# The first product of a layer's shared expert in plain fp32, with its router's columns beside it

## The diff under test

The first `w1` unit of the shared expert is no longer split. TensorE multiplies `xnT[:, 0]` (a plain fp32 copy of one 128 x 128 tile) with the load slot itself, in plain fp32. The router's 16 columns are put behind the 1365 of the shared expert's four `w1` units by GpSimd (plain in the first, as hi and lo in the other three), so that the router's separate matmuls go. The row sums of `W_out` move from one reduction on VectorE to four activations on ScalarE. The variance of the last layernorm is taken by a Square with an accumulator on ScalarE instead of statistics on VectorE. The router's ranks take two comparisons less one operation, and the router moves behind the second `w1` unit of expert 1; the product `h` of the shared expert moves behind all four. Half of the last graph product moves behind the first transposes of the attention. The first load of expert 1 now waits for the plain unit on TensorE.

```diff
-    w1_raw = [c(f"w1_raw{k}", [P, F1]) for k in range(KT)]
+    w1_whole = c("w1_whole", [P, even(F1) + E1])
+    w1_raw = [w1_whole[:, 0:F1]] + [c(f"w1_raw{k}", [P, F1]) for k in range(1, KT)]
...
+    def parts_of(g):
+
+        return g
...  (SyncE)
                 for k in range(KT):
-                    sp.wait_ge(lo_ready, unit_w1(e - 1, k) + 1)
+                    if isinstance(e, int) and e == 1 and k == 0:
+                        sp.wait_ge(used, 1)
+                    else:
+                        sp.wait_ge(lo_ready, parts_of(unit_w1(e - 1, k)))
                     load_up(w1_raw, ld_up[0], one(w1, e - 1), k)
...  (GpSimd)
             clear_pads(range(4))
+            pool.wait_ge(ld_small, 16)
+            pg.memset(w1_whole[:, F1:even(F1)], 0.0).then_inc(gate_parts, 1)
+            pg.tensor_copy(w1_whole[:, GATE], gate1_w[:, 0]).then_inc(gate_parts, 1)
+            for k in range(1, KT):
+                hi, lo = s_hi[pair_of_w1(0, k)][:, GATE], s_lo[pair_of_w1(0, k)][:, GATE]
+                pg.tensor_copy(hi, gate1_w[:, k]).then_inc(gate_parts, 1)
+                pool.wait_ge(gate_parts, 2 * k + 1)
+                pg.tensor_tensor(lo, gate1_w[:, k], hi.bitcast(F32), ALU.subtract).then_inc(gate_parts, 1)
...  (ScalarE)
-            hi_w1(0, 0)
+            act.wait_ge(ld_wout, 16)
+            for k in range(KT):
+                if k > 1:
+                    act.wait_ge(wout_sum_ready, k - 1)
+                a.activation((xn, gnn)[k % 2][:], wout_sb[:, k, 2:2 + D], ACT.Copy, accum_out=wout_sum[:, k]).then_inc(wout_sum_ready, 1)
             hi_w1(0, 1)
...
+            act.wait_ge(xnT_ps, 5)
+            a.copy(xnT[:, 0], half_tiles(3, 0)[:, 0]).then_inc(xnT_ready, 1)
+            for b in range(2):
+                act.wait_ge(xnT_ps, 5 + b)
+                a.copy(xT_hi[:, HALF_T[b]], half_tiles(3, b)).then_inc(x_hi_ready, 1)
+            act.wait_ge(xn_ready, 6)
+            act.wait_ge(x1_total_ready, 1)
+            a.activation(xn[:], x3[:], ACT.Square, scale=D ** -0.5, accum_out=x3_squares).then_inc(squares_ready, 1)
...
-            for b in range(2):
-                act.wait_ge(xnT_ps, 5 + b)
-                a.copy(xT_hi[:, HALF_T[b]], half_tiles(3, b)).then_inc(x_hi_ready, 1)
             act.wait_ge(v_ps, 2)
             act.wait_ge(gnn1_ps, 1)
-            act.wait_ge(x_lo_ready, 2)
-            a.copy(xnT[:].rearrange("p (b t) n -> p b t n", b=2), both_halves(3)).then_inc(xnT_ready, 1)
...  (VectorE)
-            dve.wait_ge(ld_wout, 16)
-            v.tensor_reduce(wout_sum, wout_sb[:, :, 2:2 + D], AX_X, ALU.add).then_inc(wout_sum_ready, 1)
+            keep_diagonal(1)
             dve.wait_ge(x2_ready, 2)
             dve.wait_ge(ld_l1_rows, 16)
             then(v.tensor_tensor(x1[:], x2[:], bout_all[:], ALU.add))
-            lo_w1(0, 0)
-            keep_diagonal(1)
             negative_q(1)
...
-            dve.wait_ge(xn_ready, 6)
-            halves_variance([x3[:, half] for half in HALF])
+            dve.wait_ge(squares_ready, 1)
+            v.tensor_scalar(var_eps[:], x3_squares, LN_EPS, None, ALU.add).then_inc(var_ready, 1)
             lo_w1(0, 3)
...
             def router_max():
-                dve.wait_ge(gate1_ps, 1)
+                dve.wait_ge(used, unit_w1(0, KT - 1) + 1)
...
-                v.tensor_tensor(rank_t[0][:], other, own, ALU.is_gt)
-                then(v.tensor_tensor(rank_t[1][:], other, own, ALU.is_equal))
-                then(v.tensor_tensor(rank_t[1][:], rank_t[1][:], below16[:], ALU.mult))
-                then(v.tensor_tensor(rank_t[0][:], rank_t[0][:], rank_t[1][:], ALU.add))
+                then(v.tensor_tensor(rank_t[0][:], other, own, ALU.subtract))
+                then(v.scalar_tensor_tensor(rank_t[1][:], rank_t[0][:], 0.0, below16[:], ALU.is_ge, ALU.mult))
+                then(v.scalar_tensor_tensor(rank_t[0][:], rank_t[0][:], 0.0, rank_t[1][:], ALU.is_gt, ALU.max))
...
             lo_w2(0, 3)
-            router()
 
             def body(e, kind, carries):
                 for k in range(KT):
-                    if k == KT // 2 and isinstance(e, int) and e == 1:
-                        gated(0, kind, carries)
                     lo_w1(e, k)
-                if not (isinstance(e, int) and e == 1):
-                    gated(e - 1, kind, carries)
+                    if k == 1 and isinstance(e, int) and e == 1:
+                        router()
+                gated(e - 1, kind, carries)
...  (TensorE)
             attend(1)
-            diffused(range(3, KT))
+            diffused(range(3, KT), HALF[0])
...
             transpose_mix(0)
+            diffused(range(3, KT), HALF[1]).then_inc(gnn1_ps, 1)
             pe.wait_ge(ld_wout, 16)
...
-            pe.wait_ge(x_hi_ready, 1)
-            for k in range(KT):
+            pe.wait_ge(gate_parts, 2 * KT)
+            pe.wait_ge(ld_up[0][0], 16)
+            pe.wait_ge(xnT_ready, 5)
+            for c0, n in CHUNK:
+                n = n + 1 + E1 if c0 + n == F1 else n
+                last = mm(bank(c0 // D)[:, 0:n], xnT[:, 0], w1_whole[:, c0:c0 + n], start=True, stop=False)
+            last.then_inc(used, 1)
+            for k in range(1, KT):
                 up_w1(0, k)
-                if k == 1:
-
-                    pe.wait_ge(xnT_ready, 5)
-                    for j in range(KT):
-                        last = mm(bank(7)[:, 0:E1], xnT[:, j], gate1_w[:, j], start=(j == 0), stop=(j == KT - 1))
-                    last.then_inc(gate1_ps, 1)
...
                 up_w1(e, 1)
-                transpose_h(e - 1, 0, kind)
-                up_w1(e, 2)
+                if isinstance(e, int) and e == 1:
+                    up_w1(e, 2)
+                    transpose_h(e - 1, 0, kind)
+                else:
+                    transpose_h(e - 1, 0, kind)
+                    up_w1(e, 2)
```

More of the change, by code:

```diff
@@ L193, in gps_kernel @@
     sums = d("sums", [P, 8])
-    x1_sum, unit_sum, mean2, x1_total, minus_mean3 = sums[:, 0:1], sums[:, 1:4], sums[:, 4:5], sums[:, 5:6], sums[:, 6:7]
+    sums_first, x1_sum, unit_sum, mean2 = sums[:, 0:2], sums[:, 0:1], sums[:, 2:5], sums[:, 5:6]
+    x1_total, minus_mean3, x3_squares = sums[:, 1:2], sums[:, 6:7], sums[:, 7:8]
     logits1 = d("logits1", [P, E1])
@@ L263, in gps_kernel @@
     mix_halves = [ps[:, i, HALF[0]].rearrange("p (t n) -> p t n", t=KT // 2) for i in (0, 7)]
-    mean2_ps = ps[:, 5, 0:1]
+    mean2_ps = ps[:, 5, 0:2]
+    GATE = slice(even(F1), even(F1) + E1)
+    gate1_out = ps[:, 2, even(F1) - 2 * D:even(F1) - 2 * D + E1]
     def both_halves(i):
@@ L311, in gps_kernel @@
     ld_gnn_b, scaled_poly_ready, zT_ps, zT_ready = sem("ld_gnn_b"), sem("scaled_poly_ready"), sem("zT_ps"), sem("zT_ready")
-    x1_ready, x1_total_ready = sem("x1_ready"), sem("x1_total_ready")
+    x1_ready, x1_total_ready, squares_ready, gate_parts = (sem(n) for n in ("x1_ready", "x1_total_ready", "squares_ready", "gate_parts"))
     wout_sum_ready = sem("wout_sum_ready")
@@ L315, in gps_kernel @@
     x_hi_ready, x_lo_ready = sem("x_hi_ready"), sem("x_lo_ready")
-    gate1_ps, negmax1_ready, exp1_ready, weights_ready = sem("gate1_ps"), sem("negmax1_ready"), sem("exp1_ready"), sem("weights_ready")
+    negmax1_ready, exp1_ready, weights_ready = sem("negmax1_ready"), sem("exp1_ready"), sem("weights_ready")
     hi_ready, lo_ready, used, pads = sem("hi_ready"), sem("lo_ready"), sem("used"), sem("pads")
@@ L434, in load_up @@
             def load_up(raw, landed, w, k):
-                sp.dma_start(raw[k][:], w[P * k:P * k + P, :]).then_inc(landed[k], 16)
+                sp.dma_start(raw[k][:, 0:F1], w[P * k:P * k + P, :]).then_inc(landed[k], 16)
             def load_down(e, u, kind):
@@ L452, in next_w2 @@
                 for k in range(KT):
-                    sp.wait_ge(lo_ready, unit_w2(e - 1, k) + 1)
+                    sp.wait_ge(lo_ready, parts_of(unit_w2(e - 1, k)))
                     load_up(w2_raw, ld_up[1], one(w2, e - 1), k)
@@ L457, in next_w3 @@
                 for u in range(W3_UNITS):
-                    sp.wait_ge(lo_ready, unit_w3(e - 1, u) + 1)
+                    sp.wait_ge(lo_ready, parts_of(unit_w3(e - 1, u)))
                     load_down(e, u, kind)
@@ L677, in _ @@
             act.wait_ge(x1_ready, 1)
-            a.activation(neg_q[:], x1[:], ACT.Copy, accum_out=x1_total).then_inc(x1_total_ready, 1)
+            act.wait_ge(wout_sum_ready, KT)
+            a.activation(xn[:], x1[:], ACT.Copy, accum_out=x1_total).then_inc(x1_total_ready, 1)
+            act.wait_ge(xnT_ps, 5)
[6 more added lines that the diff above has]
+            a.activation(xn[:], x3[:], ACT.Square, scale=D ** -0.5, accum_out=x3_squares).then_inc(squares_ready, 1)
             act.wait_ge(q_ps, 2)
@@ L859, in lo_up @@
             def lo_up(g, pair, raw):
-                dve.wait_ge(hi_ready, g + 1)
+                dve.wait_ge(hi_ready, parts_of(g))
```

(47 more changed lines are left out.)

## The computation

```
xn = layernorm(x)
x  = x + relu(sum_i diff_w[i] * adj^i (xn @ W + b)) + attention(xn) @ W_out + b_out
xn = layernorm(x)
gate = xn @ gate_w + routing_bias            # 128 x 16
weights = softmax over the 4 largest of gate, 0 elsewhere
swiglu(x, w1, w2, w3) = (a * sigmoid(a) * (x @ w2)) @ w3,   a = x @ w1
x = x + swiglu(xn, sw1, sw2, sw3)            # the shared expert
for e in range(16):
    x = x + swiglu(xn, w1[e], w2[e], w3[e]) * weights[:, e]
```

## The kernel as it stood

| what | value |
|---|---|
| median of 3 runs | 539.53 us (539.36 to 540.14) |
| the profiled execution | 539.64 us |
| its span | 537.9 us |
| TensorE busy, of the span | 97% |
| VectorE busy | 79% |
| ScalarE busy | 62% |
| 105.0 to 131.5 us: TensorE, VectorE, ScalarE busy | 23.51, 17.25, 13.29 us of 26.50 |
| the same stretch, DMA | share 1.02, 414 GB/s |
| 131.5 to 160.0 us: TensorE, VectorE, ScalarE busy | 27.95, 28.05, 22.73 us of 28.50 |
| the same stretch, DMA | share 0.95, 347 GB/s |
| 160.0 to 500.0 us: TensorE busy, DMA | 340.00 us of 340.00, 362 GB/s |

### Profiler output for the unedited kernel

The page is one execution under the profiler, slowest core; times in us unless marked ns, Lnnn a source line. Parts: engine busy times, 40 slices in busy tenths (PEclk is TensorE's granted clock), DMA queues, the critical chain, the costliest instruction groups (busy, mean ns, idle before and its releaser), DMA issues.

```text
span 537.9 us, 7561 instructions
## 1 busy us (share of the span) xinstructions
PE 523.7 (97%) x2674; PEld 406.8 (76%) x2674; DVE 427.3 (79%) x427; ACT 334.9 (62%) x313; POOL 7.5 (1%) x32
## 2 busy tenths in 40 slices
PE   8999899998999999999999999999999999999997
PEld 4665344465878888888888888888888888888885
DVE  6724510267999989899898999989899998989795
ACT  1101100146787778687777878777787877778573
POOL 2000000000100000000000000000000000000000
PEclk9988999999999999999999999999999999999999
DMA  8999999999999999999989999999999999999331
GB/s 339 423 420 422 421 421 421 422 407 416 399 287 418 410 374 327 355 396 339 401 294 372 361 365 376 344 356 329 377 357 362 338 344 403 329 373 347 117 108 68
DMA packets 36745, 190.11 MB, mean 353 GB/s; under 512 B 4059, under 2 KB 4187, under 8 KB 31221
## 3 DMA queue, kind: packets, MB, share of 16 engines
q1 hardware_dynamic: 36528, 189.70, 91.5%
q10 hardware_dynamic: 196, 0.14, 0.1%
HBM read 189.56 MB, written 0.26 MB: 353 GB/s over the span
## 4 chain that ended last, share of the span: by engine, by line
PE 82%; DMA 8%; DVE 7%; issue 1%; ACT 1%; POOL 0%; SPq 0%; DVEq 0%; POOLq 0%
PE ps L1533 29%; PE ps L1571 23%; PE ps L1537 14%; DMA w_set<-in_w 5%; PE ps L1555 4%; DVE s_lo L862 3%; DMA w_raw<-in_sw 2%; PE ps L1192 2%; PE ps L1356 1%; PE ps L1254 1%; DVE s_lo L874 1%; PE ps L1244 1%; PE ps L1373 1%; PE ps L1185 1%; PE ps L1258 1%
## 5 line engine op out<-in xcount | busy, mean ns | idle before, releaser
L862 DVE TENSOR_TENSOR s_lo<-w_raw,s_hi 128x1365 fp32r<-128x1365 f32 x136 | 209.1, 1578 | 13.4 <-ACT s_hi L635 13.0
L635 ACT CAST s_hi<-w_raw 128x1365 fp32r<-128x1365 f32 x136 | 180.5, 1337 | 28.8 <-PE ps L1537 13.2
L1533 PE MATMUL ps<-s_hi,xT_hi 128*128 128x512 f32 (+1 forms) x408 | 153.8, 377 | 0.4 <-DVE s_lo L862 0.2
L1533 PE MATMUL ps<-s_lo,xT_hi 128*128 128x512 f32 (+1 forms) x408 | 149.7, 369 | 0.0
L1537 PE MATMUL ps<-s_hi,xT_lo 128*128 128x512 f32 (+1 forms) x408 | 106.6, 369 | 0.0
L874 DVE TENSOR_TENSOR s_lo<-w_raw,s_hi 128x1536 fp32r<-128x1536 f32 x68 | 105.8, 1578 | 0.0
L647 ACT CAST s_hi<-w_raw 128x1536 fp32r<-128x1536 f32 x68 | 90.8, 1343 | 22.4 <-PE ps L1537 18.3
L1533 PEld LDWEIGHTS ps<-s_hi,xT_hi 128*128 128x128 f32 x408 | 76.6, 188 | 17.4 <-issue 0.9
L1533 PEld LDWEIGHTS ps<-s_lo,xT_hi 128*128 128x128 f32 x408 | 77.0, 189 | 12.5
L1537 PEld LDWEIGHTS ps<-s_hi,xT_lo 128*128 128x128 f32 x408 | 72.6, 189 | 6.0
L1571 PE MATMUL ps<-s_hi,hT_hi 128*128 128x512 f32 (+1 forms) x182 | 73.7, 405 | 0.2 <-DVE hT_lo L1069 0.2
(11 more groups left out here) (239 smaller groups left out, 298.3 us busy)
## 6 DMA issues: line engine op xcount, KB each, us to landing
w_raw<-in_w SPq DMA_DIRECT2D x128, 682.5 KB, 6.4
w_raw<-in_w SPq DMA_DIRECT2D x51, 768.0 KB, 6.2
w_set<-in_w SPq DMA_DIRECT2D x32, 1024.0 KB, 25.1
w_raw<-in_w SPq DMA_DIRECT2D x12, 512.0 KB, 6.4
w_raw<-in_sw SPq DMA_DIRECT2D x8, 682.5 KB, 15.8
wk_sb<-in_wk SPq DMA_DIRECT2D x2, 1024.0 KB, 16.9
wq_sb<-in_wq SPq DMA_DIRECT2D x2, 1024.0 KB, 19.0
gcn_sb<-in_gcn_w SPq DMA_DIRECT2D x2, 1024.0 KB, 13.1
```

The lines of the kernel that those rows point to most:

```text
L635: a.copy(s_hi[pair][:, 0:F1], raw[:]).then_inc(hi_ready, 1)
L862: v.tensor_tensor(s_lo[pair][:, 0:F1], raw[:], s_hi[pair][:, 0:F1].bitcast(F32), ALU.subtract).then_inc(lo_ready, 1)
L1533: mm(bank(i + c0 // D)[:, 0:even(n)], xT_hi[:, k], w[:, c0:c0 + even(n)], start=(k == 0 and w is hi), stop=False)
```

## Expected

Bounds: the attention's chain up to 131 us, VectorE from 131 to 160 us, TensorE busy without a gap after. Gains of 2.1 us and 0.7 us sum to 2.8 us, giving 536.7 us, between 535.6 and 538.0.

## Measured

Change in run time: -0.23%.

| | before | changed |
|---|---|---|
| median of 21 runs each | 539.95 us | 538.69 us |
| ratio, 95% interval | | 0.9977, 0.9969 to 0.9985 |
| the profiled execution | 539.64 us | 540.21 us |
| its span | 537.9 us | 538.5 us |

The kernel is 1.26 us faster, clear of the noise, and 2.0 us slower than forecast; the range did not hold it. Of the 2.0 us, 0.4 us is the starting point: the forecast was taken off the 539.53 us that three runs of the kernel before had given.

What follows compares the result with a forecast made beforehand.

Steps and rivals of the forecast that it cites:

- the attention's chain: Up to 131 us: taking two VectorE operations out removes nearly all of TensorE's 1.84 us wait; 2.1 us with the split graph product.
- The second stretch: From 131 to 160 us, where VectorE is busy 28.05 of 28.50 us and the limit: 0.7 us gained.
- Whatever brings it there sooner should stay gained: From 160 us on TensorE is busy without a gap, so time won before that point is kept to the end.
- The rival: Expert 1's first load, about ten us later, holds all loads; if the queue runs empty, about 541.5 us; chance of slower 0.05.

## Afterwards

### Why the prediction was right in direction and missed the size

The changed kernel took 538.69 us where 539.95 us had been, 1.26 us less; 2.8 us less was forecast. That sum had 2.1 us from the attention's chain, 0.7 us from the stretch behind it up to 160 us, and nothing from the rest.

**The main cause of the gain is an order, not the plain unit.** The prediction said that two VectorE operations held the attention's chain, a reduction of 2.29 us and a subtraction of 1.58 us. Only the second did. It waited 0.88 us for a weight load that landed at 117.7 us and for its cast, then worked for 1.58 us, and the copy of the diagonal stood behind it in VectorE's program. The kernel before with that one subtraction moved behind the attention, still split and with the reduction still on VectorE, copied the diagonal at 118.31 us in place of 120.65 us. It took 538.31 us against 539.97 us: 1.66 us less, where the whole change gave 1.26 us, or 1.82 us where two pairs of tiles kept their places, as told below. The changed kernel with the reduction back on VectorE took 538.62 us, no more than without.

**The attention's chain: the mechanism held for the subtraction, the size was 1.6 us for 2.1.** From the mean of layer 0's result to `x3`, the sum that the last layernorm takes, the kernel before took 25.02 us. Four runs with the changed kernel's attention (one of them with the reduction back on VectorE) took 23.41 to 23.44 us, 1.6 us less. Not all of TensorE's wait of 1.84 us ahead of the queries' product, which should go nearly whole, is gone: 0.26 to 0.29 us are left in them, since the queries' exponential now waits behind a cast of the next load on ScalarE. In the profiled execution of the changed kernel itself, late by 1.5 us, that load had landed in time, and the chain took 22.86 us. The mean itself came 0.24 to 0.45 us earlier in the four runs than in the trace before; the change merges two small matmuls ahead of it, but no run tried that alone.

**The second stretch: the step that failed first.** The forecast counted 0.7 us there: VectorE lost 1.5 us of work, against 0.6 us of waiting for the router's columns and 0.8 us of TensorE waiting for `h`, the shared expert's product. These three leave 0.1 us, not 0.7, and the wait had the wrong size. VectorE waited 1.31 us, since the columns ride with the last `w1` unit, and TensorE then waited 0.89 us for `h`. From `x3` to expert 1's transposes it took 45.41 us before and 45.39 us after: nothing was gained. With the router's maximum one subtraction later, and ScalarE's exponential moved to match, both waits vanished, the stretch took 44.00 us, and the kernel 537.24 us. So the work taken off VectorE was worth 1.4 us and was spent on one wait; TensorE's wait for `h` was no cost of its own but came of it.

The plain unit was costed nearly rightly. Its matmuls took 2.56 us for 1382 columns where 2.4 us had been counted and a split unit takes 1.88 us. The Trainium skill's page "FP8 and Floating Point Precision", section TensorE Precision Notes, has true fp32 as four passes through the array. Against the three products of a split unit this trace agrees in kind: 512 plain columns take 0.90 us, by the 3.60 us of four such products, and 512 columns of a split unit 0.70 us, by its 1.88 us for 1365.

**"Whatever brings it there sooner should stay gained": the step that failed second.** From expert 1's transposes to the last expert's, with the same matmuls and TensorE busy without a gap, it took 348.66 us before and 349.27 us after. The longer first load slot moves two of the six pairs of `s_hi` and `s_lo` tiles, which TensorE reads, by 64 bytes. The kernel before with the longer slot alone took 540.52 us against 539.80 us, with 349.29 us for that stretch. The changed kernel with the pairs where they were took 537.98 us, with 348.65 us for it. So the move gives back 0.6 to 0.7 us, a cost that the forecast put at nothing.

The sum by what was measured: 1.6 us won in the chain and 0.2 us ahead of it, nothing behind it, 0.6 us given back in the loop, makes 1.2 us; timed were 1.26 us. The sum leaves out the end behind the last expert's transposes, which is 0.5 to 0.9 us shorter in the trace of the kernel before than in the others, so it can't be trusted more closely than that.

**The rival did not come, but it was near.** The fear was that the loads, held by the plain unit, would let their queue run empty. The first load of expert 1 was issued at 133.42 us in place of 120.76 us, and in the profiled execution of the changed kernel the transfers did thin out behind it. The rows of windows, first of the kernel before, then of the changed one (the last two numbers are the DMA share and GB/s):

```profile
133.00:139.00 6.00, 6.00 (x34) 5.26 (x33) 5.90 (x8) 3.83 (x4) 1.81 (x1) 1.00 1.02 411
133.00:139.00 6.00, 6.00 (x30) 5.09 (x29) 4.77 (x5) 3.77 (x4) 1.81 (x1) 1.00 0.84 264
```

TensorE, VectorE and ScalarE waited for no load from 131 to 176 us, and from 131.5 to 160 us the core moved 377 GB/s on the mean, 347 GB/s before. In the run with the pairs put back, where that load was issued at 132.04 us, the share from 133 to 139 us was 1.03. So the queue bore a delay of 11.3 us without a gap and one of 12.7 us with one, and neither cost time: from `x3` to expert 1's transposes those two executions took 45.32 and 45.39 us.

Three things stay open. The plain unit was never tried by itself, so what it brings beside the order is not known; nor was the split of the last graph product, for which 0.3 us had been counted. And the end behind the last expert's transposes takes 14.3 to 14.7 us in seven traces, and 13.8 us in that of the kernel before. TensorE waits 0.3 to 0.6 us for VectorE there in the seven, two of which have the code of the kernel before at that place, and not at all in the eighth; why is not known.

### What to carry to other kernels

An engine's program is a queue: an operation that waits for a load holds whatever stands behind it, related or not. Before work is taken out of a chain, follow the chain back to what released its first late piece; if it is a load that the chain doesn't need, moving one line may give the whole gain. Work that is taken off an engine is only worth something if the engine's next operation is ready: here 1.31 us of waiting ate it. And when a tile grows, see that the operands behind it that an engine streams all the time keep their places, or time the move by itself.

### What the runs showed of the hardware that was not expected

The rate of TensorE's stream depended a little on where its moving operands lie, the tiles that it streams past its loaded weights. Means of one matmul between 317 and 457 us, first of the kernel before (busy, mean ns; 512 columns):

```profile
L1571 PE MATMUL ps<-s_lo,hT_hi 128*128 128x512 f32 x62 | 24.5, 394 | 0.0
```

And of the kernel before with the 64-byte move alone:

```profile
L1572 PE MATMUL ps<-s_lo,hT_hi 128*128 128x512 f32 x62 | 24.5, 396 | 0.0
```

Two ns in 394 look like nothing, but over the experts the move made 0.6 us, in each of the five traces that have the pairs moved, and in none of the three with the first layout or the pairs put back. Every place was a multiple of the element size, which the Trainium skill's page "SBUF — State Buffer", section Operand start alignment, asks for; that rule of legality held here on both sides of the difference. Which property of the address counts was not tried.

The granted clock of one stretch differed between executions of the same instructions. The row of windows for the changed kernel (its length, busy of TensorE, its weight loads, VectorE, ScalarE and GpSimd, then granted clock, DMA share, GB/s):

```profile
35.00:40.00 5.00, 5.00 (x25) 5.00 (x25) 0.85 (x2) 0.00 (x0) 0.00 (x0) 0.50 1.01 421
```

That is the lower of its two levels, 1.2 GHz, for the whole stretch. Four other traces have 0.72 to 0.76 there, and three have 1.00, 2.4 GHz throughout. In each of the eight TensorE had stood idle for 1.26 us up to 32.03 to 32.34 us, so the same idle time was followed by a different clock. The start of layer 1 was late only in the one execution with 0.50; the three with 1.00 reached it at 104.60 to 104.96 us, hardly sooner than the four between, at 104.81 to 105.05 us.
